# One engine per attention for the sums of the probabilities, in a reordered plan

**Trace summary.** How to read it: one execution, slowest core, us unless ns; L and a number is a source line. 1 busy time by engine, 2 the same in 40 slices (tenths; PEclk the granted TensorE clock), 3 DMA queues, 4 the chain that set the end, 5 groups by cost and what they waited for, 6 DMA issues and landing times. The chain is left out here.

```text
span 3095.3 us, 35966 instructions
## 1 busy us (share of the span) xinstructions
PE 2470.9 (80%) x12832; PEld 1507.2 (49%) x12832; DVE 2094.8 (68%) x3274; ACT 1116.1 (36%) x1554; POOL 1082.3 (35%) x731
## 2 busy tenths in 40 slices
PE   5999999999995979999998999998955546455464
PEld 4555556556554756555555655555533223233232
DVE  6997997987884865555555455545526867768675
ACT  4444444454451014434334334434413213222131
POOL 4543443443440014222322223222331523525235
PEclk9999999999997989999999999999976768676686
DMA  3001001000001130000000000000010001000000
GB/s 97 11 1 35 1 1 35 1 1 14 1 1 55 41 102 23 1 1 21 15 1 21 14 1 1 1 14 1 1 32 13 14 0 34 0 21 14 0 21 7
DMA packets 70788, 51.66 MB, mean 17 GB/s; under 512 B 12706, under 2 KB 70626, under 8 KB 70626
## 3 DMA queue, kind: packets, MB, share of 16 engines
q1 hardware_dynamic: 70628, 49.55, 5.3%
HBM read 41.15 MB, written 8.39 MB: 16 GB/s over the span
## 5 line engine op out<-in xcount | busy, mean ns | idle before, releaser
L1644 DVE TENSOR_REDUCE cross_part<-cross_ring 128x1 f32<-128x512 f32 x512 | 321.1, 682 | 76.6 <-PE cross_ring L1781 75.9
L1527 ACT ACTIVATE cross_probs<-cross_scores 128x1024 f32<-128x1024 f32 x256 | 251.0, 1024 | 241.4 <-PE cross_scores L1813 240.8
L1448 POOL TENSOR_TENSOR cross_acc_pool<-cross_acc_pool,cross_probs 128x1024 f32<-128x1024 f32 x96 | 228.0, 2375 | 253.0 <-ACT cross_probs L1527 248.2
L1527 ACT ACTIVATE latent_probs<-latent_scores 128x1024 f32<-128x1024 f32 x256 | 248.7, 1020 | 90.2 <-PE latent_scores L1809 76.0
L1617 DVE SCALAR_TENSOR_TENSOR cross_KL<-cross_ring,cross_bqkv,cross_KH 128x512 fp32r<-128x512 f32 x64 | 47.9, 750 | 306.2 <-ACT cross_KH L1499 306.2
L1781 PE MATMUL cross_ring<-cross_KH,cross_QH 64*128 64x512 f32 x512 | 176.6, 481 | 94.6 <-DVE cross_newt L1680 49.7
L1829 PE MATMUL cross_outT<-cross_probs,cross_VN 128*64 128x512 f32 x1024 | 250.8, 611 | 0.0
L1829 PE MATMUL latent_outT<-latent_probs,latent_VN 128*64 128x512 f32 x1024 | 248.2, 605 | 1.4 <-DVE latent_probs L1659 1.4
L1448 POOL TENSOR_TENSOR cross_acc_pool<-cross_probs 128x1024 f32<-128x1024 f32 x32 | 75.7, 2365 | 437.4 <-PE cross_ring L1781 242.6
L1448 POOL TENSOR_TENSOR latent_acc_pool<-latent_acc_pool,latent_probs 128x1024 f32<-128x1024 f32 x64 | 177.5, 2774 | 114.8 <-DVE latent_probs L1659 114.8
L1659 DVE TENSOR_SCALAR latent_probs<-latent_probs 128x1024 f32<-128x1024 f32 x256 | 200.1, 818 | 17.9 <-ACT latent_probs L1527 17.7
(11 more groups left out here) (304 smaller groups left out, 6230.8 us busy)
## 6 DMA issues: line engine op xcount, KB each, us to landing
latent_C<-in_ctx_dram SPq DMA_DIRECT2D x4, 1024.0 KB, 6.2
cross_C<-in_ctx_dram SPq DMA_DIRECT2D x4, 1024.0 KB, 7.9
latent_XN<-in_x_dram SPq DMA_DIRECT2D x4, 512.0 KB, 3.6
latent_WRAW<-in_L_xattn_Wkv_dram SPq DMA_DIRECT2D x16, 128.0 KB, 2.4
latent_X<-in_x_dram SPq DMA_DIRECT2D x4, 512.0 KB, 3.6
x_after<-latent_X SPq DMA_DIRECT2D x4, 512.0 KB, 2.9
experts_raw<-in_L_ffn_expert_w_dram SPq DMA_DIRECT2D x1, 2048.0 KB
experts_XN<-x_after SPq DMA_DIRECT2D x4, 512.0 KB, 3.8
```

What stands on the lines that cost most here:

```text
L1448: nc.gpsimd.tensor_tensor(acc_pool[:, :, :], first[:, :, :], probs[g % PROBS][:, :, :], ALU.add)\
L1527: nc.scalar.activation(probs[g % PROBS][:, :, :], scores[g % 2][:, :, :], ACT.Exp, scale=SCALE)\
L1644: nc.vector.reduce_max(part[:, qt, h, i:i + 1], bank[:, :], AX.X).then_inc(taken, 1)
```

**Timings so far.**

- median of 3 runs: 3098.83 us (3094.63 to 3098.9)
- the profiled execution's own time: 3097.14 us
- its span: 3095.3 us
- TensorE matmul busy, whole span: 2470.9 us (80%)
- VectorE / ScalarE / GpSimd busy: 2094.8 / 1116.1 / 1082.3 us
- from 155 to 542 us (latent): TensorE, VectorE, GpSimd busy: 365.31, 332.17, 164.58 of 387 us
- from 1472 to 1800 us (cross): TensorE, VectorE, GpSimd busy: 300.84, 173.74, 92.01 of 328 us
- granted TensorE clock in these two stretches: 1.00, 0.98

**Task.**

```python
# first context attention ("latent")
kv = ctx @ Wkv
k = apply_rope(k, cos, sin)
attn = jnp.einsum('bhnd,bhsd->bhns', q, k) * scale
attn = jnp.clip(attn, -11.0, 11.0)
attn = jax.nn.softmax(attn, axis=-1)
out = jnp.einsum('bhns,bhsd->bhnd', attn, v) @ Wo + bo

# second context attention ("cross")
scores = jnp.einsum('bshk,bthk->bhts', k, q / 8)
probs = jax.nn.softmax(scores, axis=-1)
out = jnp.einsum('bhts,bshk->bthk', probs, v) @ Wo + bo
```

**Modification.** The tiles of a step are no longer shared out: in latent VectorE adds all eight (7 additions), in cross GpSimd does. The sum unit then reads one accumulator instead of two. In the plan, the additions come behind the units of a part instead of ahead of them; in latent `kT` and the last `kv` of a step come later, and `kT` sits between scores and the product with the values; in cross the 16 maxima of a step are spread in twos, some between the two score tiles of a part; the `guess` stands up to two units behind its sum, unless a `norm` comes first.

```diff
@@ context_plan
-    front, mid, tail, late = ([[] for _ in range(steps * parts)] for _ in range(4))
+    front, between, mid, tail, late = ([[] for _ in range(steps * parts)] for _ in range(5))
...
+        if latent:
+            put(tail, s, 0, ("kv", s, 3))
+            put(mid, s, 1, ("kT", s, 1))
         if s > 0 and latent:
-            put(tail, s, 0, ("kT", s, 1), ("sum", s - 1))
+            put(tail, s, 0, ("sum", s - 1))
             put(late, s, 0, ("norm", s - 1))
-        elif latent:
-            put(tail, s, 0, ("kT", s, 1))
...
             elif more:
-                put(tail, s, 1, ("kv", s + 1, 0), ("kv", s + 1, 1))
-                put(tail, s, 2, ("q", s + 1), ("kT", s + 1, 0))
-                put(tail, s, 3, ("kv", s + 1, 2), ("kv", s + 1, 3))
+                put(tail, s, 1, ("kv", s + 1, 0))
+                put(tail, s, 2, ("kv", s + 1, 1), ("q", s + 1))
+            if more:
+                put(mid, s, 3, ("kT", s + 1, 0))
+                put(tail, s, 3, ("kv", s + 1, 2))
...
-            for d, (n, m) in enumerate(((3, 2), (3, 2), (3, 3))):
-                put(front, s, d + 1, *maxima[:n])
-                put(mid, s, d + 1, *maxima[n:n + m])
-                maxima = maxima[n + m:]
+            for d, places in enumerate(((front, between, mid), (front, between, mid), (front, between))):
+                for place in places:
+                    put(place, s, d + 1, *maxima[:2])
+                    maxima = maxima[2:]
...
-        scores = [("S", s, 2 * d), ("S", s, 2 * d + 1)]
+        scores = [("S", s, 2 * d), *between[n], ("S", s, 2 * d + 1)]
...
-        plan += clips + adds + tail[n] + late[n]
+        plan += clips + tail[n] + adds + late[n]
...
-        while plan[behind][0] not in RING and plan[behind][0] != "norm":
+        units = 0
+        while plan[behind][0] != "norm" and units < BANKS - 1:
+            units += plan[behind][0] in RING
             behind += 1
-        plan.insert(behind + (plan[behind][0] in RING), ("guess", item[1]))
+        plan.insert(behind, ("guess", item[1]))
@@ context_layer
-    BY_POOL = (0, 2, 4, 6) if latent else (0, 2, 4, 5, 6)
+    BY_POOL = () if latent else tuple(range(KT))
     BY_DVE = tuple(t for t in range(KT) if t not in BY_POOL)
...
-                    for i, acc in enumerate((acc_dve, acc_pool)):
+                    accs = [acc_dve] * bool(BY_DVE) + [acc_pool] * bool(BY_POOL)
+                    for acc in accs:
                         for h in range(2):
...
```

More of the change, by code:

```diff
@@ L1143, in context_plan @@
                 n = b + 1
-                tail[s * parts] = [("kT", s, 1), turn(n, "c", 0), ("sum", s - 1), turn(n, "c", 1)]
-                put(tail, s, 1, turn(n, "x", 0), ("kv", s + 1, 0), turn(n, "x", 1), ("kv", s + 1, 1))
-                put(tail, s, 2, turn(n, "c", 0, 1), ("q", s + 1), turn(n, "c", 1, 1), ("kT", s + 1, 0))
-                put(tail, s, 3, ("kv", s + 1, 2), ("kv", s + 1, 3))
+                tail[s * parts] = [("kv", s, 3), turn(n, "c", 0), ("sum", s - 1), turn(n, "c", 1)]
+                put(tail, s, 1, turn(n, "x", 0), ("kv", s + 1, 0), turn(n, "x", 1))
+                put(tail, s, 2, turn(n, "c", 0, 1), ("kv", s + 1, 1), turn(n, "c", 1, 1), ("q", s + 1))
             elif more:
-                put(tail, s, 1, ("kv", s + 1, 0), ("kv", s + 1, 1))
-                put(tail, s, 2, ("q", s + 1), ("kT", s + 1, 0))
-                put(tail, s, 3, ("kv", s + 1, 2), ("kv", s + 1, 3))
+                put(tail, s, 1, ("kv", s + 1, 0))
[3 more added lines that the diff above has]
+                put(tail, s, 3, ("kv", s + 1, 2))
             continue
@@ L1195, in context_plan @@
     if latent:
-        plan += [("q", 0)] + [("kv", 0, t) for t in range(2)] + [("kT", 0, 0), ("kv", 0, 2), ("kv", 0, 3)]
+        plan += [("q", 0)] + [("kv", 0, t) for t in range(2)] + [("kT", 0, 0), ("kv", 0, 2)]
     else:
@@ L1235, in context_layer @@
     VW = 128 if latent else 256
-    BY_POOL = (0, 2, 4, 6) if latent else (0, 2, 4, 5, 6)
+    BY_POOL = () if latent else tuple(range(KT))
     BY_DVE = tuple(t for t in range(KT) if t not in BY_POOL)
+    POOL_ADDS, DVE_ADDS = (max(len(tiles) - 1, 0) for tiles in (BY_POOL, BY_DVE))
     plan = context_plan(latent, B, NP, KT)
@@ L1445, in _ @@
                     else:
-                        pool.wait_ge(pool_added, s * (len(BY_POOL) - 1) + j - 1)
+                        pool.wait_ge(pool_added, s * POOL_ADDS + j - 1)
                         first = acc_pool
@@ L1524, in _ @@
                         was, at = divmod(g - PROBS, KT)
-                        mine, added = (BY_POOL, pool_added) if at in BY_POOL else (BY_DVE, dve_added)
-                        act.wait_ge(added, was * (len(mine) - 1) + adds_until(at, mine))
+                        if at in BY_POOL:
+                            act.wait_ge(pool_added, was * POOL_ADDS + adds_until(at, BY_POOL))
+                        else:
+                            act.wait_ge(dve_added, was * DVE_ADDS + adds_until(at, BY_DVE))
                     nc.scalar.activation(probs[g % PROBS][:, :, :], scores[g % 2][:, :, :], ACT.Exp, scale=SCALE)\
@@ L1670, in _ @@
                     else:
-                        dve.wait_ge(dve_added, s * (len(BY_DVE) - 1) + j - 1)
+                        dve.wait_ge(dve_added, s * DVE_ADDS + j - 1)
                         first = acc_dve
@@ L1833, in _ @@
                     s = item[1]
-                    pe.wait_ge(dve_added, (s + 1) * (len(BY_DVE) - 1))
-                    pe.wait_ge(pool_added, (s + 1) * (len(BY_POOL) - 1))
-                    for i, acc in enumerate((acc_dve, acc_pool)):
+                    if BY_DVE:
+                        pe.wait_ge(dve_added, (s + 1) * DVE_ADDS)
+                    if BY_POOL:
+                        pe.wait_ge(pool_added, (s + 1) * POOL_ADDS)
+                    accs = [acc_dve] * bool(BY_DVE) + [acc_pool] * bool(BY_POOL)
+                    for acc in accs:
                         for h in range(2):
-                            last = nc.tensor.matmul(bank[HEAD[h], :], ones[:, :], acc[:, h, :], start=i == 0, stop=i == 1)
+                            last = nc.tensor.matmul(bank[HEAD[h], :], ones[:, :], acc[:, h, :], start=acc is accs[0],
+                                                    stop=acc is accs[-1])
                     last.then_inc(full, 1)
```

**Estimate beforehand.** The prediction took TensorE as the bound in both context attentions and summed gains of 62 + 29 + 26 = 117 us, with additions about neutral, to forecast 2982 us, range 2925 to 3055 us.

**After the run.** Run time stayed within half a per cent, down by 0.48%.

The changed kernel takes 3083.85 us (median, 3080.81 to 3085.02) against 3098.86 us for the kernel before in the same session: a ratio of 0.9952 with a 95% interval of 0.9935 to 0.9969. It is faster, by 15 us, where 117 us were forecast.

A forecast was written before the change was run, and what follows sets the result against it.

The forecast's parts named there:

- the sum's matmuls: Sum unit, both attentions: dropping one accumulator removes four matmuls per step, about 0.97 us; 62 us won over 64 steps.
- the rotated keys: Latent: TensorE's waits for rotated keys, 43 us over 32 steps, shrink by two thirds as the turning stands later; 29 us.
- the guess in cross: Cross: the third maximum's wait for the guess's bank, 53 us in all, falls behind a score tile; half won, 26 us.
- the additions: Latent: VectorE's seven additions alone take 8.5 us per step against 9.0 us for three beside GpSimd; about neutral.
- GpSimd in cross is off the path: Cross: GpSimd doing all the additions is off the path; additions counted as about neutral.
- The rival reading: Cross, from the experiments: GpSimd adding alone slows VectorE, whatever the order; cross stays at about 1110 to 1125 us.

**Why the prediction was wrong.**

The prediction had the right direction and was far off in size: 2982 us forecast, 3083.85 us measured. It had three gains, 62 us from the sum's matmuls (half of them in each attention), 29 us from the rotated keys in latent and 26 us from the guess in cross, and held the additions to be neutral. Of what is missing in the span, 90 us are in cross, which became 33.5 us longer where 57 us were to be won, and 14 us in latent. The direction is right only because latent's gain of 45.6 us outweighed cross's loss; it says nothing for the forecast of cross.

**The step that failed: the wait for the guess in cross, "With two maxima ahead of a score tile, the wait falls behind that tile; as the next ring wait will take some of it back, I count half, 26 us".** The third row maximum behind a sum uses the bank that VectorE's guess must empty first, and TensorE idled for it. The wait for the guess did fall behind the tile (49.7 us of waits became 5.7 us). But the next maximum needs a bank that VectorE empties only after the guess and the two norm operations, and in the new order the second score tile stands behind that maximum. So 73.5 us of waits for the maxima appeared, 2.04 us each, and in or behind nearly all of the longer ones TensorE's clock fell to half (0.50 for 6.7 us in one step; 29 falls in cross instead of 13, and 0.94 instead of 0.98 over the whole of it). Cross became 33.5 us longer. This is the main cause of the small gain, and two runs show it: with the maxima alone back in their old places the kernel took 3048.7 us instead of 3083.85 us, and with only the norm moved behind the maxima it took 3000.57 us. The prediction did say that the next ring wait would take some of the gain back; it looked at the wait's first link and did not follow VectorE's own order to the link after it.

Of the 33.5 us, idle time is 18 us by the rows. Busy time grew by 15 us although about 31 us of matmuls had gone, so some 46 us fall to the lower clock; this is an estimate. The run with only the norm moved has the same matmuls as the changed kernel and a clock of 0.99: it has 46 us less idle time and 37 us less busy time, so both count. *TensorE: Matmul & The Clock Gate* of the Trainium skill, section "What's actually happening", says that the array runs at either of two clocks, 1.2 and 2.4 GHz, and that its recent activity decides which; the trace agrees on the two levels, with stretches at 0.50 and at 1.00, and eight matmuls of one shape in 3.63 us in a stretch almost wholly at the lower clock (0.52) and in 1.94 us at the higher.

**The sum's matmuls: a sum loses four of its eight, and all of their time was counted as won, "four are about 0.97 us; over 64 steps that is 62 us".** The size of the matmuls was right (in one step of cross before, the second four took 0.95 us up to the start of the next matmul); that all of it lies on the path was not. In cross about 18 us came back as a wait of 0.60 us per step before the first maximum, which the program lets wait for VectorE's write of Q's low part; the second half of the sum used to fill it. That wait is there in the changed kernel, with the maxima put back and with the norm moved; with the additions shared again, and so both halves of the sum there, it is not. In latent TensorE's busy time fell by 22.6 us; why not by 31 us stays open.

**The rotated keys: the waits of TensorE for them in latent were to shrink by two thirds, 29 us.** Mechanism right, size somewhat large: these waits fell from 49.1 to 28.8 us over latent, by 20 us. The rotation's addition on GpSimd now starts when VectorE starts adding probabilities, and takes a median of 1637 ns instead of 734 ns. Latent as a whole gained 45.6 us where 60 us were forecast.

**The additions in latent: seven on VectorE alone were to cost about what three did beside GpSimd.** Right: 9.3 us per step for seven against 9.0 us for three, where 8.5 us were forecast. In the timeline after, two additions of VectorE take 2.89 us together, where before one took 3.3 us beside a GpSimd that was adding too.

**"GpSimd in cross is off the path", so that its adding alone costs nothing.** Half right. TensorE waits for GpSimd nowhere, but GpSimd's additions lengthen VectorE's norm (its two operations take 1141 and 1040 ns instead of 692 and 781 ns), and that norm now stood on the path. The rival reading, that GpSimd adding alone is what costs, fell. With the maxima in their old places and GpSimd alone adding, cross took 1086.2 us, no more than the 1089.1 us before (with 31 us of matmuls less, so a smaller cost is not excluded); with the additions shared again in the new order the kernel took 3160.23 us, and there the norm's last operation met GpSimd's first addition and took 2669 ns.

**What to carry to other kernels.**

Before moving work into the shadow of a wait, follow each engine's own order one link further: the next unit needs a buffer too, and the engine that empties it may have other work ahead of that. Keep independent work ahead of a unit that has to wait for a buffer, and on the emptying engine put work that nobody waits for (here the norm) behind the emptying: that one move took the kernel from 3083.85 to 3000.57 us. Matmuls taken off the busiest engine pay only as far as what follows them is ready (here about 18 of 31 us in cross came back as a wait).

**What the runs showed of the hardware that was not expected.**

VectorE and GpSimd stall each other by when they start. With the additions of cross shared again in the new order, an operation of VectorE on SBUF that takes 0.69 us took 2.71 us when GpSimd's addition (2.44 us) had started 0.28 us ahead of it. In latent the rotation's addition on GpSimd took 1.64 instead of 0.73 us beside VectorE's additions. VectorE's maxima, which read PSUM, took 680 to 683 ns in every one of these kernels. *SBUF — State Buffer* of the Trainium skill, section "Who interferes with whom", says that a VectorE instruction with two inputs in SBUF contends with a GpSimd instruction that reads SBUF, that the pair of ports they share is an exclusive lock, and that the order of issue decides who blocks; the traces agree (2.71 us is about the rest of GpSimd's 2.44 us and then its own time). The maxima stayed free of it, as that page says of reductions on trn2.

TensorE's clock followed short waits, and not in every step alike. In one step after the change it fell to 0.50 in the middle of a wait of 1.89 us that began 2.0 us after one of 0.60 us had ended, and stayed there for 6.7 us. In the kernel before, with a single wait of 1.65 us at the same place, one step kept 1.00 (from 1663 to 1672 us) and another fell to 0.51 for 3 us (from 1600 to 1603 us), after the wait had ended. Over cross it fell 13 times with 30 such waits of 1.65 to 1.72 us before the change, and 29 times with 31 waits of 1.88 us or more after it.
